# Both batches skewed through two attentions, the tail in token halves, and narrower scores in attention 2

## The chip, the cores and the metric

One NeuronCore of one Trainium2 chip runs the whole program. TensorE (PE) multiplies, VectorE (DVE), ScalarE (ACT) and GpSimd (POOL) work elementwise, SyncE (SP) issues the DMAs. The time is device microseconds for one execution, and lower is better. The kernel before takes 354.4 us, the median of three runs (354.09 to 357.5).

## The reference

Four conditioned blocks run one after the other on x of shape (2, 512, 128), two batches of 512 tokens with 16 heads of 8 channels:

```python
def block0(x, c):   # linear attention: softmax over q's channels and over k's tokens
    xn = layer_norm(x); q, k, v = xn@Wq+bq, xn@Wk+bk, xn@Wv+bv
    y = softmax(q, channels) @ (softmax(k, tokens).T @ v)
    return x + c * (silu(layer_norm(y)*(1+scale)+shift) @ out_W + out_b)
def block1(x, c):   # two gated MLPs, hidden sizes 128 and 256
    x = x + g1 * (gelu(mod(ln(x))@w1 + b1) @ w2 + b2)
    return x + g2 * (gelu_tanh(mod(ln(x))@w3 + b3) @ w4 + b4)
def block2(x, c):   # attention with rotary positions, then an MLP of 512
    q, k = rope(xn@Wq), rope(xn@Wk)
    x = x + g1 * (softmax(q@k.T * 8**-0.5) @ (xn@Wv)) @ Wo
    return x + g2 * (gelu(mod(ln(x))@W1) @ W2)
def block3(x, c):   # cosine attention with a bias of 512 x 512, then an MLP of 512
    q, k = q/|q| * exp(min(scale_mul, log 100)), k/|k|
    x = x + g1 * (softmax(q@k.T + bias) @ v) @ proj_w.T + ...
    return x + g2 * (gelu_tanh(mod(ln(x))@fc1) @ fc2 + b)
```

## The kernel before

Activations lie transposed, 128 channels on the partitions and (batch, token) on the columns, so every dense step is a `128x512` product per batch. PSUM has eight banks of 512 columns. Every engine runs its own list of instructions, written out in order by hand in the functions of `build` (`@block.tensor`, `@block.vector` and so on), and waits on semaphores; an instruction that waits holds up all that is written after it on its engine. fp32 products are two instructions each.

Each normalisation (`norm`) is a chain: `center` on PE (L391), square on ACT (L1067), `variance` on PE (L396), Ln and Exp on ACT (L1076, L1078), one or two steps on DVE (L746, L749 or L751). `update` (L763) is the gated residual. An MLP is `mlp_first` (L412), a gelu on ACT (`mlp`, L1088) and `mlp_second` (L420). Both batches go through each stage before the next one starts.

Queries and keys of an attention are split into a high and a low part (rows of fp32r), written to DRAM scratch by SP (`send`, L319 and L323), and read back in groups of four heads (`stage`, L335 and L340): head j of a group has 32 rows, at partitions 32j. There are 8 groups of 4 heads (NG), 4 key tiles each, so 128 score products (NE).

Attention 1 (block 2) needs each query's maximum first. A pass of 64 pairs (`max_product` L489 on PE, `maximum` L839 on DVE) runs 13 pairs ahead of the waves (`wave`): a pair of scores (L504), two exponentials (L1184), and every second wave the `values` of four heads (L544). Group maxima go back as a row of the query operand (`turn_max` L515, `m_row` L1134, `stage_m` L346). Score banks are a ring of three.

Attention 2 (block 3) needs no pass where a bound on the logits holds (`by_bound` chooses; here it does): `score` (L527) multiplies all 128 rows against keys that are zero outside their head's 32 rows, ACT takes two banks at a time (L1169), DVE multiplies four heads by exp(bias) in one instruction (L908, 32 of them, n = 0 to 31), and PE forms the values. Score banks are a ring of three pairs, the exponentials' buffer `prob` holds 16 heads. After every 8 n the sums of a pair of groups are inverted, spread and multiplied in (`turn_sums`, `invert`, `widen`, `spread`, `normalise`).

After each attention come `project` (L623), the residual, a norm and the MLP. The bias's maxima, shift and exponential (L928 to L956, L1163) are computed in attention 1's last waves and ahead of attention 2. POOL fills constants and adds gate times bias to the residual (`biased`, L1273).

## Time and profile before

| | |
|---|---|
| median of 3 runs | 354.4 us |
| profiled execution, time | 351.12 us |
| profiled execution, span of the core | 349.3 us |
| PE, DVE, ACT, POOL busy | 83%, 65%, 65%, 7% |
| mean granted clock of TensorE | 0.936 of full speed |
| DMA engines, mean | 74 GB/s |

The span runs from the first to the last instruction; the profiled execution's time is 1.8 us more. A stretch's row gives what each engine was busy in it. PE's busy share is high nearly everywhere, because ends of its pipelined matmuls are modelled, so it doesn't name the bound by itself; the waits and the chain that ended last do.

### The profile page before, as it was taken

What the parts mean: (1) busy time and instruction counts of PE and PEld (TensorE: products, weight loads), DVE (VectorE), ACT (ScalarE), POOL (GpSimd) and SP (SyncE); (2) the same over time, 40 slices, a digit from 0 to 9 for tenths busy, and PEclk for the clock granted to TensorE, in tenths of its full rate; (3) what the DMA queues carried; (4) which work ended last, traced back from release to release, by engine and by line L of the source; (5) the groups of instructions that cost most, each with busy time, mean ns of one, the idle gap of its engine ahead of it and who ended that gap; (6) DMA issues with size and microseconds to landing.
All of it is one profiled execution on the core that took longest, in us unless ns stands there. A gap on an engine that the chain in (4) does not pass through costs nothing.

```text
span 349.3 us, 3981 instructions
## 1 busy us (share of the span) xinstructions
PE 288.5 (83%) x1388; PEld 120.4 (34%) x1390; DVE 225.9 (65%) x259; ACT 228.8 (65%) x353; POOL 24.5 (7%) x23
## 2 busy tenths in 40 slices
PE   8789989836687787777779979873999999997886
PEld 3556523412222222222222323332434444453332
DVE  2873231779979878979943210274999999994201
ACT  5558676330268888887876275478989898882280
POOL 9400330000000000000000001100000000000300
PEclk9999899975569999999987999996999999999999
DMA  7931900057402210220000000016842210000001
GB/s 231 423 144 27 334 1 0 12 147 249 136 0 64 62 44 21 62 61 6 3 3 0 2 0 0 0 45 195 280 142 61 62 57 6 0 2 0 0 1 67
DMA packets 11657, 25.75 MB, mean 74 GB/s; under 512 B 1968, under 2 KB 2096, under 8 KB 11120
## 3 DMA queue, kind: packets, MB, share of 16 engines
q1 hardware_dynamic: 11632, 25.43, 21.9%
q8 instruction: 13, 0.21, 0.3%
q14 instruction: 12, 0.10, 0.1%
HBM read 18.48 MB, written 8.91 MB: 78 GB/s over the span
## 4 chain that ended last, share of the span: by engine, by line
PE 45%; DVE 30%; ACT 14%; issue 5%; DMA 2%; SPq 2%; ACTq 0%; DVEq 0%
DVE prob L908 20%; PE ps L504 9%; PE ps L544 7%; PE ps L420 5%; ACT prob L1184 5%; PE ps L412 4%; PE ps L391 4%; PE ps L396 4%; DVE mx L839 3%; ACT lnv L1076 2%; PE ps L381 1%; ACT rstd L1078 1%; ACT mrow L1134 1%; DMA kg<-split_k 1%; PE ps L623 1%
## 5 line engine op out<-in xcount | busy, mean ns | idle before, releaser
L1184 ACT ACTIVATE prob<-ps 128x512 f32<-128x512 f32 x128 | 70.0, 595 | 25.0 <-PE ps L504 22.9
L839 DVE TENSOR_REDUCE mx<-ps 128x2 f32<-128x1024 f32 x64 | 76.8, 1221 | 13.3 <-PE ps L489 13.3
L908 DVE TENSOR_TENSOR prob<-prob,bias_k 128x2048 f32<-128x2048 f32 x32 | 70.9, 2281 | 3.6 <-ACT prob L1169 3.6
L544 PE MATMUL ps<-prob,vx 128*32 128x512 f32 x512 | 70.2, 622 | 1.3 <-DVE prob L908 1.0
L1169 ACT ACTIVATE prob<-ps 128x1024 f32<-128x1024 f32 x64 | 62.1, 1032 | 7.9 <-PE ps L527 5.2
L504 PE MATMUL ps<-qg,kg 32*128 32x512 f32 x128 | 34.3, 523 | 23.7 <-ACT prob L1184 20.8
L527 PE MATMUL ps<-qg,kg 128*128 128x512 f32 x128 | 41.2, 441 | 5.8 <-DVE vx L801 5.6
L489 PE MATMUL ps<-kg,qg 32*128 32x512 f32 x128 | 36.5, 578 | 10.2 <-DMA kg<-split_k 5.9
L1273 POOL TENSOR_SCALAR state_b<-state,gate_b 128x512 f32<-128x512 f32 x10 | 15.9, 1601 | 304.1 <-DVE state L763 304.0
L504 PEld LDWEIGHTS ps<-qg,kg 32*128 32x128 f32 x128 | 13.7, 194 | 63.4 <-ACT prob L1184 47.6
L527 PEld LDWEIGHTS ps<-qg,kg 128*128 128x128 f32 x128 | 22.4, 198 | 34.6 <-ACT prob L1169 20.6
L412 PE MATMUL ps<-xm,weights 128*128 128x512 f32 x44 | 20.7, 605 | 5.7 <-DVE xm L751 3.8
L763 DVE SCALAR_TENSOR_TENSOR state<-ps,gate,state_b 128x512 f32<-128x512 f32 x10 | 7.5, 751 | 24.4 <-PE ps L420 20.3
L751 DVE SCALAR_TENSOR_TENSOR xm<-ps,ln_a,rstd 128x512 f32<-128x512 f32 x10 | 7.5, 751 | 23.9 <-ACT rstd L1078 23.9
L1067 ACT ACTIVATE sq<-ps 128x512 f32<-128x512 f32 x16 | 9.5, 594 | 19.9 <-PE ps L391 19.9
L420 PE MATMUL ps<-hid,weights 128*128 128x512 f32 x44 | 20.1, 595 | 0.0
L1076 ACT ACTIVATE lnv<-ps,weights 128x512 f32<-128x512 f32 x16 | 10.9, 683 | 13.3 <-PE ps L396 13.3
L489 PEld LDWEIGHTS ps<-kg,qg 32*128 32x128 f32 x128 | 13.4, 210 | 15.8 <-DVE mx L839 8.8
L544 PEld LDWEIGHTS ps<-prob,vx 128*32 128x32 f32 x512 | 10.4, 109 | 23.1 <-issue 10.2
L396 PE MATMUL ps<-sq,weights 128*128 128x512 f32 x32 | 16.7, 623 | 1.6 <-ACT sq L1067 1.6
L391 PE MATMUL ps<-state,weights 128*128 128x512 f32 x28 | 16.6, 699 | 1.0 <-DVE state L763 1.0
L1088 ACT ACTIVATE hid<-ps,hid_b 128x512 f32<-128x512 f32 x22 | 13.8, 691 | 1.3 <-PE ps L412 0.9
(162 smaller groups left out, 297.8 us busy)
## 6 DMA issues: line engine op xcount, KB each, us to landing
qg<-split_q SPq DMA_DIRECT2D x16, 256.0 KB, 2.7
kg<-split_k SPq DMA_DIRECT2D x64, 64.0 KB, 2.3
weights<-weights_in SPq DMA_DIRECT2D x1, 2052.0 KB, 14.2
weights<-weights_in SPq DMA_DIRECT2D x1, 1536.0 KB, 9.7
bias_k<-bias_by_key SPq DMA_DIRECT2D x1, 1024.0 KB, 17.6
weights<-bias_by_query SPq DMA_DIRECT2D x1, 1024.0 KB, 4.8
split_q<-rows_q SPq DMA_DIRECT2D x2, 512.0 KB, 7.3
split_k<-rows_k SPq DMA_DIRECT2D x2, 512.0 KB, 8.2
```

Of the source, the lines that this page charges most:

```text
L391: mm(ps[:, b, :], center_w, src[:, b, :], start=True, stop=True).then_inc(s_xc, 1)
L396: mm(ps[:, 2 + b, :], ones, sq[:, b, :], start=True, stop=True).then_inc(s_var, 1)
L412: mm(ps[:, 4 + c % 4, :], w(w1, j * P), xm[:, b, :], start=True, stop=True).then_inc(s_m1, 1)
L420: return mm(ps[:, b, :], w(w2, j * P), hid[:, j, b, :], start=(j == 0), stop=(j == nb - 1))
L489: mm(ps[:, max_bank(p) + u, :], qg[i % RING][rows, qt * P:(qt + 1) * P], kg[i % RING][rows, j, :], start=True, stop=True).then_inc(s["a_sc ...
L504: mm(ps[:, score_bank(v, e), :], kg[i % RING][rows, j, kt * P:(kt + 1) * P], qg[i % RING][rows, :], start=True, stop=True).then_inc(s["b_r ...
L527: mm(ps[:, score_bank(v, e), :], kg[i % RING][:, j, kt * P:(kt + 1) * P], qg[i % RING][:], start=True, stop=True).then_inc(s["b_raw"], 1)
L544: last = mm(ps[SP * j:SP * (j + 1), out_bank(v, i // 2), :], vx[:, i, kt, j, :], prob_of(4 * n + j), start=(i % 2 == 0 and kt == 0), stop= ...
L839: V.tensor_reduce(dst, ps[:, max_bank(p):max_bank(p) + 2, :], AX.X, ALU.max).then_inc(s["a_max"], 1)
L908: V.tensor_tensor(four, four, bk_sb[kt].unsqueeze(1).to_broadcast([P, HG, T]), ALU.mult).then_inc(s["dv_biased"], 1)
L1169: A(prob[:, 2 * n % NPROB:2 * n % NPROB + 2, :], ps[:, 2 * n % ring:2 * n % ring + 2, :], ACT.Exp).then_inc(s["b_exp"], 2)
L1184: A(prob_of(e), ps[:, score_bank(v, e), :], ACT.Exp).then_inc(s["b_exp"], 1)
```

## The change

It reorders the work of the two batches, moves steps between engines and removes some DMAs from the path. By place:

- **Front.** The query bias of block 0 is added by PE (a product of ones and the bias row, accumulated) instead of by DVE. Only 6 of 11 hidden-bias products stay ahead of the first MLP. The bias preparation of attention 2 (maxima, shift, flag, and its exponential into a new buffer `bk_exp`) moves from attention 1's last waves to block 1's MLPs.
- **First operands.** The first group's query and key operands of each attention are built on chip: `first_operand` replicates 8 x 4 rows by a product with a selection matrix, ACT or DVE rounds it, DVE subtracts. The first `stage` from DRAM is gone; scores of group 0 use `kfirst`.
- **Attention 1.** Only batch 0 is prepared ahead of the first maxima. Batch 1's four products stand between the first max pairs (`second_batch`), ACT copies them out, and POOL does their rotary step, split and low parts (10 instructions). Products of zeros (`keep_warm`) are added in the pass. In waves 52 to 62 PE, ACT and DVE also do batch 0's projection, residual, norm 5 and the first two MLP products.
- **Between the attentions.** `between_attentions` finishes batch 0's MLP, norm 6, query, key and values, and interleaves batch 1's projection, norm 5 and first MLP products.
- **Attention 2.** Batch 1's second MLP products, norm 6, query, key and values stand between the scores of groups 0 to 2; batch 0's projection, norm 7 and two MLP products stand in the second half. POOL does the high and low parts. Scores use the head's 32 rows (operands at partitions 32j) except in groups 2 and 3; in groups 4 and 5 four stand together. Score banks are two pairs instead of three, except in groups 4 and 5.
- **Tail.** Batch 1's last sums, spread, projection, norm 7 and MLP go in two halves of 256 tokens, beside batch 0's remaining MLP (`last_batch`); the output of batch 1 is two DMAs.

```diff
+                    def batch0_under_waves(h):
+                        first = NE // 2 - LAG // 2
+                        if h == first + 1:
+                            pe.wait_ge(s["a_max"], NE // 2 - 1)
+                            project(0, 0)
...
+                        if h == first + 3:
+                            center(5, 0)
...
+                        if h in (first + 9, first + 11):
+                            mlp_first(2, 0, (h - first - 9) // 2)
...
-                        mm(ps[:, score_bank(v, e), :], kg[i % RING][:, j, kt * P:(kt + 1) * P], qg[i % RING][:],
+                        rows = slice(0, P) if i in (2, 3) else slice(SP * j, SP * (j + 1))
+                        keys = kg[i % RING][:, j, :] if i in (2, 3) else keys_of(i, j)
+                        mm(ps[:, score_bank(v, e), :], keys[:, kt * P:(kt + 1) * P], qg[i % RING][rows, :],
...
+            def first_operand(a, t):
+                src = ((xn[0:SP, 0, :], junk[0][0:SP, :]), (xn[0:SP, 0, :], qs[0:SP, 0, :]))[a][t]
+                pe.wait_ge(att[a]["qf"], t + 1)
+                mm(ps[:, ((2, 3), (4, 5))[a][t], :], wt["select"][0:SP, :], src,
+                   start=True, stop=True).then_inc(att[a]["selected"], 1)
...
+                            if n == 0:
+                                values(0, 3)
+                                update(4, 1, s_m2, 4)
+                            if n == 3:
+                                norm(6, 1)
+                            if n == 5:
+                                clamp(1, 0)
+                            if n == 6:
+                                clamp(1, 1)
+                                scaled(1, 0)
+                            if n == 9:
+                                scaled(1, 1)
+                            if n == 11:
+                                for g in range(GB):
+                                    values(1, g)
...
+                            if n == 22:
+                                update(5, 0, att[1]["proj"], 0)
+                            if n == 27:
+                                norm(7, 0)
...
+            s = att[1]
+            for b in range(B):
+                biased_batch(5, b)
+                for t in range(2):
+                    high(s, b, t, (xn, qs)[t][:, b, :])
+                    low(s, b, t, (xn, qs)[t][:, b, :])
```

**Attention 1's last waves, on PE.** Before, the last waves hold scores (`qg,kg`), values (`prob,vx`), one product of sums and the two bias products:

```order
L544 MATMUL ps<-prob,vx 32x512 x4
L504 MATMUL ps<-qg,kg 128x512 x2
L571 MATMUL ps<-osb,weights 128x512
L504 MATMUL ps<-qg,kg 128x512 x2
L544 MATMUL ps<-prob,vx 32x512 x4
L504 MATMUL ps<-qg,kg 128x512 x4
L544 MATMUL ps<-prob,vx 32x512 x4
L504 MATMUL ps<-qg,kg 128x512 x4
L544 MATMUL ps<-prob,vx 32x512 x4
L504 MATMUL ps<-qg,kg 128x512 x2
L599 MATMUL ps<-diag,weights 128x512
L601 MATMUL ps<-over_all,weights 128x1
```

Now the same waves carry batch 0's projection (`hid`), centring (`state`), variance (`sq`) and MLP products (`xm`):

```order
L698 MATMUL ps<-hid,weights 128x512
L611 MATMUL ps<-qg,kg 128x512 x2
L457 MATMUL ps<-sq,weights 128x512
L611 MATMUL ps<-qg,kg 128x512 x2
L665 MATMUL ps<-prob,vx 32x512 x4
L435 MATMUL ps<-warm 128x512
L611 MATMUL ps<-qg,kg 128x512 x2
L475 MATMUL ps<-xm,weights 128x512
L611 MATMUL ps<-qg,kg 128x512 x2
L665 MATMUL ps<-prob,vx 32x512 x4
L611 MATMUL ps<-qg,kg 128x512 x2
L475 MATMUL ps<-xm,weights 128x512
```

The bias products are gone from the waves, and seven full-width products and three of zeros stand there.

**Between the attentions, on PE.** Before, after attention 1's projections, the list is the MLP of both batches and then queries, keys and values:

```order
L412 MATMUL ps<-xm,weights 128x512 x7
L420 MATMUL ps<-hid,weights 128x512 x5
L391 MATMUL ps<-state,weights 128x512
L420 MATMUL ps<-hid,weights 128x512
L396 MATMUL ps<-sq,weights 128x512
L420 MATMUL ps<-hid,weights 128x512 x2
L391 MATMUL ps<-state,weights 128x512
L396 MATMUL ps<-sq,weights 128x512
L647 MATMUL ps<-xm,weights 128x512 x2
L649 MATMUL ps<-weights,xm 128x128 x4
L657 MATMUL ps<-xc,weights 128x512
```

Now it holds batch 0's chain with batch 1's pieces in its gaps (`osb` is the last product of sums, `hid` with L698 the projection, L534 query and key, L527 the first operands):

```order
L483 MATMUL ps<-hid,weights 128x512 x4
L692 MATMUL ps<-osb,weights 128x512
L452 MATMUL ps<-state,weights 128x512
L457 MATMUL ps<-sq,weights 128x512
L698 MATMUL ps<-hid,weights 128x512
L452 MATMUL ps<-state,weights 128x512
L534 MATMUL ps<-xm,weights 128x512
L457 MATMUL ps<-sq,weights 128x512
L534 MATMUL ps<-xm,weights 128x512
L550 MATMUL ps<-xc,weights 128x512
L550 MATMUL ps<-sq,weights 128x512
L475 MATMUL ps<-xm,weights 128x512 x2
```

Batch 1's second MLP products (`hid`, 4 of them) have left this stretch for attention 2.

**Attention 2's start, on DVE.** Before, the multiplications by exp(bias) run without a break until the first reciprocal:

```order
L908 TENSOR_TENSOR prob<-prob,bias_k 128x2048 x13
L864 RECIPROCAL inv<-ps 128x32
L908 TENSOR_TENSOR prob<-prob,bias_k 128x2048 x3
L873 TENSOR_TENSOR hid<-osb,ps 128x512
L908 TENSOR_TENSOR prob<-prob,bias_k 128x2048 x5
```

Now:

```order
L1281 TENSOR_TENSOR prob<-prob,bias_k_exp 128x2048
L1133 TENSOR_TENSOR vx<-ps,weights 128x16x8
L1075 SCALAR_TENSOR_TENSOR state<-ps,gate,state 128x512
L1281 TENSOR_TENSOR prob<-prob,bias_k_exp 128x2048 x3
L1058 SCALAR_TENSOR_TENSOR xn<-ps,ln_a,rstd 128x512
L1061 TENSOR_SCALAR xm<-xn,ln_b 128x512
L1281 TENSOR_TENSOR prob<-prob,bias_k_exp 128x2048 x2
L1142 TENSOR_SCALAR lnv<-ps 128x512
L1281 TENSOR_TENSOR prob<-prob,bias_k_exp 128x2048
L1142 TENSOR_SCALAR rstd<-ps 128x512
L1103 TENSOR_TENSOR xn<-xn,lnv 128x512
L1281 TENSOR_TENSOR prob<-prob,bias_k_exp 128x2048 x3
```

Batch 1's residual, norm, clamp and scaling stand between the multiplications.

## Rows read from the trace of the kernel before

**Rows 1.** Page, part 4: shares of the span in the chain that ended last.

```profile
DVE prob L908 20%; PE ps L504 9%; PE ps L544 7%; PE ps L420 5%; ACT prob L1184 5%; PE ps L412 4%; PE ps L391 4%; PE ps L396 4%; DVE mx L839 3%; ACT lnv L1076 2%; PE ps L381 1%; ACT rstd L1078 1%; ACT mrow L1134 1%; DMA kg<-split_k 1%; PE ps L623 1%
```

**Rows 2.** Windows: stretch, length, busy us (count) PE PEld DVE ACT POOL; PEclk, DMA share, GB/s.

```profile
0.00:62.51 62.51, 55.35 (x209) 28.81 (x210) 27.34 (x61) 39.60 (x58) 18.23 (x19) 0.97 0.43 162
62.51:78.76 16.25, 10.29 (x38) 5.28 (x37) 11.88 (x20) 5.17 (x14) 0.00 (x0) 0.87 0.32 89
78.76:92.99 14.23, 9.60 (x26) 3.55 (x27) 14.16 (x15) 0.59 (x1) 0.00 (x0) 0.50 0.61 198
92.99:102.08 9.09, 6.74 (x33) 2.14 (x34) 7.14 (x8) 5.43 (x10) 0.00 (x0) 0.51 0.15 55
102.08:170.10 68.02, 50.80 (x398) 15.51 (x402) 58.36 (x59) 55.66 (x105) 0.00 (x0) 1.00 0.14 41
170.10:192.20 22.10, 18.09 (x90) 5.25 (x89) 11.05 (x23) 15.72 (x30) 0.00 (x0) 0.85 0.01 2
192.20:244.58 52.38, 40.94 (x109) 18.07 (x111) 17.37 (x32) 31.60 (x51) 3.12 (x2) 0.94 0.14 40
244.58:317.03 72.45, 71.22 (x417) 30.80 (x416) 72.45 (x38) 62.56 (x68) 0.00 (x0) 0.99 0.23 74
317.03:349.30 32.27, 25.46 (x75) 10.96 (x76) 6.14 (x9) 12.46 (x18) 3.12 (x2) 1.00 0.05 18
```

**Rows 3.** Timeline, front part: start us, us, engine, line; idle before and releaser in brackets.

```profile
13.45 0.68 DVE L982 TENSOR_TENSOR qs<-ps,weights 128x512 f32<-128x512 f32 x1
...
43.23 1.49 ACT L1088 ACTIVATE hid<-ps,hid_b 128x512 f32<-128x512 f32 x2 [0.42 <-PE ps L412]
...
45.13 1.61 DVE L763 SCALAR_TENSOR_TENSOR state<-ps,gate,state_b 128x512 f32<-128x512 f32 x2 [2.75 <-PE ps L420]
```

**Rows 4.** Groups by line: the reduction over the query bias, and a reciprocal of 64 columns.

```profile
L928 DVE TENSOR_REDUCE bmax<-weights 128x4 f32<-128x2048 f32 x1 | 2.3, 2276 | 0.0
...
L994 DVE RECIPROCAL qsum<-qsum 128x64 f32<-128x64 f32 x2 | 1.1, 553 | 0.1
```

**Rows 5.** Timeline, the start of attention 1's maxima.

```profile
77.93 0.80 PE L489 MATMUL ps<-kg,qg 32*128 32x512 f32 x4 [5.92 <-DMA kg<-split_k]
```

**Rows 6.** Timeline: values and scores at the two clock levels.

```profile
98.20 1.94 PE L544 MATMUL ps<-prob,vx 128*32 128x512 f32 x8
...
105.35 1.07 PE L544 MATMUL ps<-prob,vx 128*32 128x512 f32 x8
...
106.35 0.50 PE L504 MATMUL ps<-qg,kg 32*128 32x512 f32 x2
```

**Rows 7.** Timeline: GpSimd (POOL) beside VectorE.

```profile
0.71 5.29 POOL L1261 MEMSET kg<- 128x2048 f32 x3 [0.29 <-POOLq L1379]
...
4.27 1.75 DVE L964 COPY ln_a<-weights 128x2 f32<-128x2 f32 x1
...
222.04 1.56 POOL L1273 TENSOR_SCALAR state_b<-state,gate_b 128x512 f32<-128x512 f32 x1 [3.94 <-DVE state L763]
...
222.64 0.49 DVE L749 TENSOR_SCALAR xm<-xn,ln_b 128x512 f32<-128x512 f32 x1
```

**Rows 8.** Timeline, between the attentions: one step of each kind.

```profile
206.43 1.28 ACT L1088 ACT_TABLE_LOAD   x1
...
207.73 2.42 ACT L1088 ACTIVATE hid<-ps,hid_b 128x512 f32<-128x512 f32 x4
...
218.33 1.12 PE L396 MATMUL ps<-sq,weights 128*128 128x512 f32 x2
```

**Rows 9.** Timeline, attention 2: four 128-row scores.

```profile
250.15 1.20 PE L527 MATMUL ps<-qg,kg 128*128 128x512 f32 x4
```

**Rows 10.** Page, part 5: the multiplications by exp(bias).

```profile
L908 DVE TENSOR_TENSOR prob<-prob,bias_k 128x2048 f32<-128x2048 f32 x32 | 70.9, 2281 | 3.6 <-ACT prob L1169 3.6
```

**Rows 11.** Timeline, the tail: the last MLP's products.

```profile
329.91 1.13 PE L412 MATMUL ps<-xm,weights 128*128 128x512 f32 x2 [1.21 <-DVE xm L751]
...
338.94 7.03 PE L420 MATMUL ps<-hid,weights 128*128 128x512 f32 x16
```

More of the change, by code:

```diff
@@ L831, in softmax @@
+                    for g in range(3):
+                        values(0, g)
                 def softmax(v):
@@ L1354 @@
     qkv = d["L3_cond_qkv_w"].T
+    select = np.zeros((P, P), f)
+    for row in range(SP):
+        select[row, ROLES * row:ROLES * row + SHIFT_ROLE] = 1
     parts = {
```

1014 lines of the change are left out of this document (733 added, 281 removed).

## The prediction

> **What bounds it now.** I read the shares of the chain that ended last first [rows 1]: DVE's multiplication by exp(bias) has 20%, and the rest is spread over short PE and ACT steps. So one stretch is bound by an engine and the others by one step waiting for the next. The windows [rows 2] say which. In attention 2's loop DVE is busy 72.45 of 72.45 us: 32 multiplications of 2.28 us [rows 10]. PE is nearly as full (71.2). Between the attentions 52.38 us pass with ACT busy 31.6 and DVE 17.4: a serial chain that both batches go down one after the other. The tail's 32.27 us are of the same kind. Attention 1's waves are latency-bound (DVE 58, ACT 56 of 68 us). The last waves (22.10 us, clock 0.85) have DVE half idle, and ahead of the first maxima PE waits 5.92 us for the keys to come back from DRAM [rows 5].
>
> **The change, part by part.** All against the profiled execution (span 349.3, time 351.12 us).
>
> *Front, −1.6.* Two additions of 0.68 us leave DVE's path, PE's product takes their place [rows 3]. Five hidden-bias products go off PE, but ACT waited only 0.42 us there, which is what they can give. The bias maxima (2.28 us [rows 4]) go under DVE's 2.75 us of waiting for the second product [rows 3]; the cover has 0.5 us to spare, and all of the preparation laid bare would cost about 5.
>
> *First operands and one batch ahead, −5.3.* The 16.25 us ahead of the first maximum lose the 5.92 us round trip, and DVE (11.88 busy) does one batch's rotation instead of two. Back comes a selection product (1.12 us, as an fp32 product [rows 8]), a rounding 0.6 and a subtraction 0.75. Removed 5.9 + 1.9, added 2.5.
>
> *The maximum pass, +2.4.* Batch 1's products stand between pairs. A full-width product is 0.88 us (7.03 for 8 [rows 11]), and 14.16 of 14.23 us are DVE's already; PE then becomes later by about 2.0 over four products. POOL's rotation may hold small DVE steps, +0.8; keeping the clock up gives −0.4.
>
> *First waves, −1.1.* Six waves take 9.09 us at clock 0.51, and values and scores shrink from 1.94 to 1.07 at full clock [rows 2, 6]. The zero products may hold the clock; latency remains, so I take 8.0.
>
> *Last waves, +3.* Seven full-width products (6.2 us), three of zeros and ACT's square and root enter; the bias products (about 1.9) leave, and the slower clock of this stretch (0.85 [rows 2]) costs about 3. DVE's reciprocal of 512 columns is not in the trace: 64 columns take 0.55 [rows 4], so 8 of those give 4.4 above, one plain step 0.7 below; I take 3.3. It lies in DVE's idle half. Nothing hidden and nothing given back would be 6.2, 0.9 of zeros and 1.5 of ACT, +8.6; less 1.9 and 3 that is 3.7, and I take 0.7 as hidden.
>
> *Between the attentions, −24.4.* I count from the last exponential to DVE's first multiplication. Only batch 0 is needed, and its projection, norm and first products are done. The chain, cumulative, with steps of rows 8 (fp32 product with handover 1.2; ACT or DVE step 0.65 to 0.8 [rows 3, 7]): last values and table load 2.0; four gelus 4.4; last second product 5.4; residual 6.3; centring 7.6; square 8.6; variance 9.8; batch 1's projection in the list 10.6; root 11.4; norm 12.7; query and key products, square, block sums 17.8; clamp 18.6; root 19.9; scaling 20.6; selection 22.4; rounding and subtraction 24.0; first score 24.8; two exponentials (62.56/68 = 0.92 each [rows 2]) 27.2. I take 28. Under it ACT also does two table loads (1.28) and batch 1's four gelus (2.42), done by 24.9: cover for them is 0 to 1 us.
>
> *Attention 2's loop, +13.7.* DVE is the bound, so each step it gains counts whole: values 0.9, two residuals 1.5, two norms 1.9, two clamps 1.3, two scalings 1.3 (6.9, with handovers 7.2). PE gets some 16 products of 0.88 (14–15 us); it gives back the scores' difference: four 128-row scores take 1.20 [rows 9], two 32-row ones 0.50 [rows 6], and where neighbours stand in other rows I take 0.65 less per n, 24 times, 15 us. That cancels, but in single places PE is late for DVE: +3.5, of it 1.5 at the start and 1.6 in groups 2 and 3, which have 128-row scores and two bank pairs. POOL gets six high and low parts. Its step is 1.56 us for one input [rows 7]. Below, they cost DVE nothing (the 0.49 us step inside POOL's 1.56 is as long as ever); above, DVE waits for each whole (6 × 1.56 = 9.4), as a copy of two columns does that starts inside POOL's memset and ends with it, after 1.75 us [rows 7]. Memset and multiplication are both long; DVE's operation here has two inputs from the same memory, as the copy has not. I take 3.0, a third. If batch 1's parts are late the stage for group 4 is, and with it PE's scores.
>
> The Trainium skill ("SBUF — State Buffer", Who interferes with whom) says that DVE and GpSimd share one pair of ports as an exclusive lock, and that the loser waits for the whole instruction. By that rule each of POOL's six operations would stand whole on DVE; the trace agrees with it beside the memset and not beside the row at 222.64 (0.49 us). By the latter row the loop's term would be 10.7, by the rule 20.1.
>
> *Tail, −10.6.* From 317.03 to the last residual 29.7 us pass: 12.9 to the first MLP product, 9.0 to the first second product, 7.0, and 0.8 [rows 2, 11]. With halves of 256 columns (a step about 0.6 of the whole) that overlap, and batch 0's norm already done, I estimate 8.6, 5.5, 4.5 and 0.5, with the table load inside: 19.1. PE then has 14 products, 12.3 us, so it isn't the bound.
>
> Sum: −1.6 −5.3 +2.4 −1.1 +3 −24.4 +13.7 −10.6 = −23.9. Profiled that is a span of about 325 and a time of 327; against the median of the runs shown (354.4, 3.3 above the profiled one), 330.5.
>
> **The rivals.**
> 1. *GpSimd holds DVE for its whole operation.* For it: the copy in rows 7. Against it: 222.64 in the same rows. Loop +6.4 more, rotation in attention 1 +2: **339**.
> 2. *The work doesn't hide.* The lists run in order, so a PE product that waits for ACT holds all scores behind it. Last waves +8.6 instead of 3, stalls in the loop 10 instead of 3.5: 330.5 + 5.6 + 6.5 = **342.6**. For it: PE is at 71.2 of 72.45 in the loop. It has a second form: batch 1's ten POOL steps in attention 1 must each be under about 2.1 us, or the maxima's row of batch 1 comes late; at 3 us each 8 us late, **338**. Against: attention 1's waves have 10 us of slack in DVE and 12 in ACT [rows 2].
> 3. *The pieces fit better*: no POOL wait, stalls of 1, last waves even: 330.5 − 3 − 2.5 − 2 = **323**.
> 4. *Slower: half clock in attention 2.* The change makes the loop's scores 32-row products, and the pass and the first waves, made of such products, ran at 0.50 and 0.51 [rows 2]. With values at 1.94 and four scores side by side at about 0.9 (twice 0.50 is the upper bound [rows 6]), PE would need 2.8 us per n against DVE's 2.28 minus gains: about 0.6 × 32 = 19, and 16 added products twice as long, 14 more: **363**. It decides once the half clock covers some three quarters of the loop; at a half it still ends at 347. Against it: 68 us of waves of the same products ran at 1.00, and a PE that falls behind idles less.
>
> **How the numbers follow.** The forecast, with its own range 324 to 337 (POOL's term 0 to 6, stalls 1 to 7, the chain between the attentions ±2), has 0.62; rival 1 0.14; rival 2 0.12; rival 3 0.06; rival 4 0.04; 0.02 I leave to things not thought of. The range, 321 to 343, takes in all but rival 4 and the edges of the others. About 1% is what a measurement of this kernel can tell from no change. Rival 4 gives slower with most of its 0.04, together 0.05; its partly clocked form gives 0.03 within 1%; faster holds the remaining 0.92.
>
> **What the changed profile would show.** First maximum near 73 us, with no DMA wait ahead of it; a gap between max pairs where a 128-row product stands. The last exponential of attention 1 near 190, the first multiplication near 218 (my largest term: if 28 us between them is 35, the forecast is wrong by 7). The loop's last multiplication near 304, with its 32 multiplications at 2.28: a longer one beside a POOL row is rival 1. DVE idle ahead of them with PE scores as releaser is rival 2, PEclk near 0.5 in the loop rival 4. PE must not wait for a DMA ahead of group 4. End of the span near 325. What would make it wrong above all: a stall in an in-order list that I've taken as hidden.

## The result, and the profile after

The changed kernel takes 323.55 us, the median of four runs (322.13 to 324.06); the runs of before beside it have a median of 354.25. The ratio is 0.912, with a 95% interval of 0.905 to 0.919. The profiled execution took 322.13 us with a span of 320.3, 29.0 us less than the one of before; the forecast was 23.9 less. Some executions of a kernel fall into a second state, a few per cent longer at a lower granted clock; ratios and medians here are of the others.

The windows of the changed kernel, cut at the same events as [rows 2] (columns as there):

```profile
0.00:60.73 60.73, 58.10 (x217) 30.09 (x218) 35.88 (x77) 39.62 (x58) 18.15 (x20) 0.97 0.44 168
60.73:71.09 10.36, 9.62 (x34) 4.00 (x33) 7.72 (x12) 4.54 (x10) 2.54 (x2) 1.00 0.34 104
71.09:86.99 15.90, 15.43 (x62) 5.94 (x63) 14.77 (x16) 5.83 (x13) 11.30 (x10) 1.00 0.32 95
86.99:93.76 6.77, 5.07 (x38) 1.73 (x38) 6.70 (x8) 5.43 (x10) 0.00 (x0) 1.00 0.50 183
93.76:161.62 67.86, 50.79 (x398) 15.45 (x402) 58.29 (x59) 55.69 (x105) 0.00 (x0) 1.00 0.14 41
161.62:184.31 22.69, 21.84 (x103) 6.33 (x102) 5.92 (x7) 16.39 (x31) 0.00 (x0) 1.00 0.01 2
184.31:212.89 28.58, 26.59 (x72) 9.88 (x72) 10.43 (x17) 21.25 (x31) 5.26 (x5) 1.00 0.15 46
212.89:296.40 83.51, 78.88 (x457) 28.47 (x456) 82.39 (x52) 72.26 (x84) 22.96 (x6) 1.00 0.19 62
296.40:320.30 23.90, 19.27 (x86) 12.71 (x82) 4.83 (x11) 11.00 (x23) 1.56 (x1) 0.97 0.08 25
```

Granted clock: 1.00 from the first operands to the last multiplication, where before it was 0.50 and 0.51 in the pass and the first waves behind it. VectorE is busy 82.39 of 83.51 us in attention 2's loop, so it is still the bound there; TensorE's 78.88 is not far behind. GpSimd now works 22.96 us in that loop, on six operations. Stretch against stretch:

| stretch | before | after | difference | forecast |
|---|---|---|---|---|
| front | 62.51 | 60.73 | −1.8 | −1.6 |
| first operands, one batch | 16.25 | 10.36 | −5.9 | −5.3 |
| maximum pass | 14.23 | 15.90 | +1.7 | +2.4 |
| first waves | 9.09 | 6.77 | −2.3 | −1.1 |
| waves | 68.02 | 67.86 | −0.2 | 0 |
| last waves | 22.10 | 22.69 | +0.6 | +3 |
| between the attentions | 52.38 | 28.58 | −23.8 | −24.4 |
| attention 2's loop | 72.45 | 83.51 | +11.1 | +13.7 |
| tail | 32.27 | 23.90 | −8.4 | −10.6 |
| sum | 349.30 | 320.30 | −29.0 | −23.9 |

(The stretch of first waves holds five waves in both kernels, not six as the prediction counted.)

**Between the attentions**, timeline of the changed kernel: the table load behind the last exponential, the four gelus, batch 0's residual, its query, the first operand, the first exponentials, the first multiplication.

```profile
184.33 1.28 ACT L1518 ACT_TABLE_LOAD   x1
...
186.12 2.42 ACT L1502 ACTIVATE hid<-ps,hid_b 128x512 f32<-128x512 f32 x4
...
190.81 0.75 DVE L1075 SCALAR_TENSOR_TENSOR state<-ps,gate,state 128x512 f32<-128x512 f32 x1 [12.37 <-PE ps L483]
...
203.36 0.75 DVE L1099 SCALAR_TENSOR_TENSOR xn<-ps,weights,lnv 128x512 f32<-128x512 f32 x1
...
208.58 0.75 DVE L1111 SCALAR_TENSOR_TENSOR kfirst<-osb,weights,ps 128x512 fp32r<-128x512 f32 x1
...
210.85 3.91 ACT L1657 ACTIVATE prob<-ps 128x1024 f32<-128x1024 f32 x4
...
212.89 2.29 DVE L1281 TENSOR_TENSOR prob<-prob,bias_k_exp 128x2048 f32<-128x2048 f32 x1 [2.46 <-ACT prob L1657]
```

The forecast chain had the gelus end at 4.4 us (here 4.2: 186.12 + 2.42 − 184.31), the residual at 6.3 (7.3), the query's scaling at 20.6 (19.8), the last subtraction at 24.0 (25.0) and the first multiplication at 28 (28.6). The links are steps of the kinds that [rows 8] show.

**Attention 2's loop**, timeline: VectorE's multiplications beside GpSimd's cast, its subtraction of two operands, and its addition to the residual.

```profile
233.40 8.20 DVE L1281 TENSOR_TENSOR prob<-prob,bias_k_exp 128x2048 f32<-128x2048 f32 x3
233.51 2.65 POOL L1837 CAST hid<-xn 128x512 fp32r<-128x512 f32 x1 [11.60 <-DVE xn L1103]
...
236.24 3.20 POOL L1832 TENSOR_TENSOR hid<-xn,hid 128x512 fp32r<-128x512 f32 x1
...
274.48 5.65 POOL L1820 TENSOR_SCALAR state_b<-state,gate_b 128x512 f32<-128x512 f32 x1 [26.33 <-DVE state L1075]
```

The three multiplications at 233.40 take 2.73 us each instead of 2.28. GpSimd's addition, 1.56 us with one short VectorE step beside it [rows 7], takes 5.65 here. Each engine's operations grow beside the other's; the runs with more and with fewer GpSimd operations, below, test whether one causes the other. The multiplications' group on the page:

```profile
L1281 DVE TENSOR_TENSOR prob<-prob,bias_k_exp 128x2048 f32<-128x2048 f32 x32 | 74.0, 2354 | 2.9 <-ACT prob L1657 2.8
```

The multiplications take 2354 ns in the mean, 73 ns more than in [rows 10]: 32 of them make 2.3 us. The idle time ahead of them is 2.9 us, of which 2.5 stand ahead of the first and belong to the stretch before.

### The profile page after: what moved, and what is told of

Its sections match the earlier page's. It is cut to its first block and busy times, and to the rows that moved or that the text cites. A ratio compares the mean times of both kernels' runs of the same rounds, so it can differ in the third digit from the quotient of the medians.

```text
span 320.3 us, 4120 instructions
## 1 busy us (share of the span) xinstructions
PE 285.6 (89%) x1455; PEld 114.6 (36%) x1455; DVE 226.9 (71%) x255; ACT 232.0 (72%) x361; POOL 61.8 (19%) x44
## 2 busy tenths in 40 slices
DMA packets 10618, 23.98 MB, mean 75 GB/s; under 512 B 1697, under 2 KB 2081, under 8 KB 10081
## 5 line engine op out<-in xcount | busy, mean ns | idle before, releaser
L1165 DVE TENSOR_REDUCE mx<-ps 128x2 f32<-128x1024 f32 x64 | 76.8, 1222 | 10.3 <-PE ps L596 10.3
L1281 DVE TENSOR_TENSOR prob<-prob,bias_k_exp 128x2048 f32<-128x2048 f32 x32 | 74.0, 2354 | 2.9 <-ACT prob L1657 2.8
L611 PE MATMUL ps<-qg,kg 32*128 32x512 f32 x112 | 27.9, 488 | 16.8 <-ACT prob L1686 15.7
L1820 POOL TENSOR_SCALAR state_b<-state,gate_b 128x512 f32<-128x512 f32 x8 | 16.6, 2082 | 79.5 <-DVE state L1075 54.5
L644 PE MATMUL ps<-qg,kg 32*128 32x512 f32 (+1 forms) x112 | 26.9, 478 | 3.5 <-ACT prob L1657 2.1
L1854 POOL TENSOR_SCALAR state_b<-state,gate_b 128x512 f32<-128x512 f32 x2 | 7.2, 3608 | 114.6 <-DVE state L1075 114.6
L611 PEld LDWEIGHTS ps<-qg,kg 32*128 32x128 f32 x112 | 11.1, 181 | 50.6 <-ACT prob L1686 38.3
L596 PE MATMUL ps<-kg,qg 32*128 32x512 f32 x112 | 28.0, 495 | 0.3
L644 PEld LDWEIGHTS ps<-qg,kg 32*128 32x128 f32 (+1 forms) x112 | 11.3, 183 | 30.8 <-ACT prob L1657 19.1
L483 PE MATMUL ps<-hid,weights 128*128 128x512 f32 x36 | 17.3, 603 | 0.1
L435 PE MATMUL ps<-warm 128*128 128x512 bf16 x47 | 15.6, 426 | 1.7 <-DVE warm L1051 1.2
L1075 DVE SCALAR_TENSOR_TENSOR state<-ps,gate,state 128x512 f32<-128x512 f32 x4 | 3.0, 751 | 19.2 <-PE ps L483 12.4
L1483 ACT ACTIVATE lnv<-ps,weights 128x512 f32<-128x512 f32 x15 | 10.3, 687 | 5.2 <-PE ps L457 5.2
```

What stands on the lines that cost most here:

```text
L483: return mm(ps[:, branch_bank(k, b), :], w(w2, j * P), hid[:, j, b, :], start=(j == 0), stop=(j == nb - 1))
L596: mm(ps[:, max_bank(p) + u, :], qg[i % RING][rows, qt * P:(qt + 1) * P], keys_of(i, j), start=True, stop=True).then_inc(s["a_score"], 1)
L611: mm(ps[:, score_bank(v, e), :], keys_of(i, j)[:, kt * P:(kt + 1) * P], qg[i % RING][rows, :], start=True, stop=True).then_inc(s["b_raw"], 1)
L644: mm(ps[:, score_bank(v, e), :], keys[:, kt * P:(kt + 1) * P], qg[i % RING][rows, :], start=True, stop=True).then_inc(s["b_raw"], 1)
L1165: V.tensor_reduce(dst, ps[:, max_bank(p):max_bank(p) + 2, :], AX.X, ALU.max).then_inc(s["a_max"], 1)
L1281: V.tensor_tensor(four, four, bk_exp[:, kt, :].unsqueeze(1).to_broadcast([P, HG, T]), ALU.mult).then_inc(s["dv_biased"], 1)
```

## The experiments

Each run's stretches are cut at the same events. In this table the pass reaches to the first exponential, 0.5 to 0.8 us later than above, and the last waves begin with the last row of maxima handed to TensorE. Where an edit doesn't reach, pass, last waves, the stretch between and the loop repeat within 0.1 us from run to run (the loop of the run without zeros excepted), the waves within 0.8 and the tail within 1. What lies ahead of the first maximum took 71.1 to 75.5 us with the same instructions, so whole times differ more than some edits do, and the two differences ahead of it in the table above (−1.8 and −5.9) are less certain than the others. The stretches, each from one profiled execution, are what the edits are judged by. The last column is a median of two to four executions, and of one where an asterisk stands.

| run | pass | waves | last waves | between | loop | tail | median us |
|---|---|---|---|---|---|---|---|
| before | 15.03 | 76.57 | 21.82 | 52.40 | 72.44 | 32.28 | 354.25 |
| after | 16.43 | 74.36 | 22.43 | 28.58 | 83.51 | 23.90 | 323.55 |
| no zeros | 21.82 | 76.54 | 22.13 | 28.60 | 86.29 | 24.69 | 330.42 |
| parts off GpSimd | 16.38 | 74.57 | 22.42 | 28.59 | 83.24 | 23.94 | 323.12 |
| only low parts off GpSimd | 16.43 | 74.86 | 22.44 | 28.58 | 83.51 | 23.96 | 324.71* |
| 128-row scores | 16.37 | 74.35 | 22.44 | 28.57 | 87.32 | 24.00 | 328.54 |
| 32-row scores | 16.37 | 74.35 | 22.42 | 28.58 | 83.47 | 22.92 | 322.95 |
| batch 0 behind the waves | 16.38 | 74.36 | 17.87 | 44.54 | 83.49 | 23.68 | 336.00 |
| norm 7 behind the loop | 16.41 | 74.64 | 22.41 | 28.59 | 82.51 | 33.16 | 330.74 |
| eight more, two inputs | 16.39 | 74.47 | 22.44 | 28.58 | 91.34 | 24.14 | 333.33* |
| eight more, one input | 16.44 | 74.55 | 22.42 | 28.58 | 86.17 | 24.75 | 325.91* |
| before with zeros | 20.71 | 74.86 | 21.86 | 52.39 | 72.45 | 32.25 | 355.64 |
| one output DMA | 16.38 | 74.71 | 22.41 | 28.59 | 83.51 | 24.02 | 325.26 |
| batch 0's tail cut | 16.43 | 75.10 | 22.42 | 28.58 | 83.51 | 23.98 | 322.90* |

### Do the products of zeros hold the clock?

```diff
-                            if v == 0 and p > 5:
-                                keep_warm(2, 0 if p < 10 else 1)
-                        if v == 0:
-                            keep_warm(2, 1)
...
-                            if v == 0 and h in (1, 2):
-                                keep_warm(2, out_bank(v, 0))
...
-                    keep_warm(1, (7, 0, 1, 2)[n])
...
-                    keep_warm(8, 7)
```

(and the three in the last waves; the last line is eight products of zeros ahead of the first pair of maxima)

> The changed kernel without its products of zeros in attention 1 (ahead of the first maximum, between the pairs of maxima, in waves 1 and 2 and in the last waves); the computation is the same. Theory A (the zeros hold TensorE's clock, and the clock is what the first and last waves gain by): the pass and the first five waves run again at a granted clock near 0.5, as rows 2 show of before; the five waves go from 6.8 us back to about 9, the last waves from 22.7 us to about 24, the pass is unchanged or 0.5 us shorter; span 320.3 + 3 = about 323.5. Theory B (batch 1's products between the pairs and batch 0's in the last waves are enough to hold it): clock stays at 1.00, time the same within 1 us, about 320. Theory C (the zeros only stand in the way): 1 to 2 us faster, 318.5.

Windows of this run: the pass and the waves.

```profile
74.03:95.85 21.82, 18.52 (x46) 6.93 (x46) 15.68 (x16) 5.83 (x14) 11.27 (x10) 0.58 0.27 80
95.85:172.39 76.54, 56.76 (x426) 17.37 (x430) 64.80 (x68) 61.35 (x116) 0.00 (x0) 0.95 0.16 50
```

Theory A holds in kind: the clock is 0.58 in the pass and 0.95 in the waves. Its price was far off: the pass takes 5.4 us more, since batch 1's products now stand in it and TensorE (18.52 busy) is late at this clock: VectorE is busy 15.68 of the 21.82 us and waits the other 6.1 for scores, where in the changed kernel 1.1 us are idle. The waves take 2.2 more. The last waves don't need the zeros at all (22.13 against 22.43). The execution that these windows show took 335.85 us and the other three 329.19 to 333.05, so the sizes hold for this one alone. The loss of clock is in all four, 0.936 to 0.943 in the mean where the changed kernel's four have 0.988 to 0.995. The loop's 2.8 us more, with the same instructions, may belong to this execution only, and nothing is read from them.

The other way round, the zeros alone in the kernel before:

```diff
                             for u in range(2):
                                 max_product(p, u)
+                            if v == 0:
+                                keep_warm(2, 2)
...
+                            if v == 0 and h in (1, 2):
+                                keep_warm(2, 7)
```

> The kernel before, with two products of zeros behind each of the 13 pairs of maxima ahead of the waves and two each in waves 1 and 2: the one part of the change that holds the clock, alone. Theory A (VectorE bounds the pass, and the clock matters only in the first waves): the pass at a granted clock near 1.00 stays within 0.7 us of 15.0, the waves go from 76.6 to about 74.4, the span falls by 2 to 3 us, and the last waves are as before. Theory B (the zeros add to TensorE's list): pass 2 us longer, net nothing. Theory C (the clock would have risen anyway): nothing moves.

Windows: up to the first maximum, the pass, the waves.

```profile
66.18:79.08 12.90, 7.28 (x30) 4.08 (x29) 10.64 (x18) 3.85 (x12) 0.00 (x0) 0.86 0.38 107
79.08:99.79 20.71, 20.36 (x58) 5.34 (x57) 15.85 (x15) 0.59 (x1) 0.00 (x0) 0.59 0.42 143
99.79:174.65 74.86, 55.68 (x430) 17.09 (x434) 64.84 (x67) 61.34 (x116) 0.00 (x0) 1.00 0.14 43
```

The pass runs at 0.59 in spite of the zeros, TensorE is busy 20.36 of 20.71 us, and it takes 5.7 us more; the waves gain 1.7. In all the kernel is 1% slower (ratio 1.010, interval 1.006 to 1.015). That is theory B in kind, at nearly three times its price. Parts of the same windows: ahead of the first maxima, in the pass, and at its end.

```profile
76.00:78.00 2.00, 0.00 (x0) 0.00 (x0) 1.12 (x2) 1.15 (x5) 0.00 (x0) 0.50 0.73 246
79.50:94.00 14.50, 14.50 (x36) 3.58 (x34) 10.95 (x11) 0.00 (x0) 0.00 (x0) 0.50 0.55 187
96.00:98.00 2.00, 2.00 (x11) 0.67 (x10) 1.46 (x2) 0.59 (x1) 0.00 (x0) 0.99 0.01 2
```

The clock had fallen before the pass began, while TensorE waited 5.62 us for the keys (5.92 in the kernel before [rows 5]). From 79.5 to 94 us TensorE was busy all of the time, and the clock stayed at 0.50 until 96 us: the zeros cost their length at half speed and came too late for the pass, and only the waves had their gain. In the changed kernel that wait is gone, and the clock doesn't fall here; without the wait but also without zeros it falls too (the run above). So neither holds the clock alone. That the missing wait and the zeros are enough together is my reading: the changed kernel also has batch 1's products in the pass, which this run lacks.

### What does GpSimd cost VectorE?

Batch 1's high parts to ScalarE and its low parts to VectorE:

```diff
+                    A(qh[t][:, 1, :], (xn, qs)[t][:, 1, :], ACT.Copy).then_inc(att[1]["hi"], 1)
+                    V.tensor_tensor(ql[t][:, 1, :], (xn, qs)[t][:, 1, :], qh[t][:, 1, :].bitcast(F32),
+                                    ALU.subtract).then_inc(s["lo"], 1)
...
-                for t in range(2):
+                for t in range(2 if b == 0 else 0):
                     high(s, b, t, (xn, qs)[t][:, b, :])
                     low(s, b, t, (xn, qs)[t][:, b, :])
```

> The changed kernel with batch 1's high and low parts of attention 2 taken from GpSimd: ScalarE makes the two high parts, VectorE the two low parts (0.68 us each). Theory A (GpSimd delays VectorE's long multiplications only in part): the four POOL operations of 2.6 to 3.2 us leave, the multiplications beside them fall from up to 3.4 us to 2.28, which gives back 2.3 us, and VectorE gains 1.4 us of subtractions: the loop goes from 83.5 to about 82.6 us, span about 319.4. Theory B (each GpSimd operation blocks VectorE whole, four times 1.3 to 1.6 us, 5 to 6 us): loop about 79.5, span about 316.5. Theory C (the longer multiplications have another cause, such as TensorE's reading of the same buffer): the loop grows by the 1.4 us, span about 321.7.

The mean multiplication falls to 2.296 us (1.9 us in all), VectorE gains 1.4 us, and the loop is 0.3 us shorter: theory A in kind, where it says 0.9. With the low parts alone on VectorE:

```diff
                     high(s, b, t, (xn, qs)[t][:, b, :])
-                    low(s, b, t, (xn, qs)[t][:, b, :])
+                    if b == 0:
+                        low(s, b, t, (xn, qs)[t][:, b, :])
```

> The changed kernel with only batch 1's two low parts of attention 2 moved from GpSimd to VectorE; the high parts stay on GpSimd. Theory A (a two-input operation of GpSimd beside VectorE's multiplications costs it about 0.95 us, a one-input one 0.3): VectorE gains 1.4 us of subtractions and gets 1.9 back, multiplications of 2.30 us in the mean, loop about 83.0. Theory B (each kind costs the same, 0.45): multiplications 2.32 in the mean, loop about 84.0.

Groups of the page, first of the run with both parts moved, then of the one with the low parts:

```profile
L1290 DVE TENSOR_TENSOR prob<-prob,bias_k_exp 128x2048 f32<-128x2048 f32 x32 | 72.4, 2296 | 3.1 <-ACT prob L1677 3.1
```

```profile
L1290 DVE TENSOR_TENSOR prob<-prob,bias_k_exp 128x2048 f32<-128x2048 f32 x32 | 72.9, 2314 | 2.9 <-ACT prob L1669 2.8
```

From 2354 to 2314 are 1.3 us for two subtractions, 0.6 each; from 2314 to 2296 are 0.6 us for two casts, 0.3 each. The loop stays at 83.51, as VectorE's own 1.4 us of subtractions use up what it gets back. In both numbers the run lies between the two theories. To tell the kinds apart, eight more operations of GpSimd, of either kind, behind batch 1's parts.

```diff
+            for n in range(8):
+                if n:
+                    gp.wait_ge(s_extra, n)
+                G.tensor_tensor(wt["cos"], bk_sb[0], bk_sb[1], ALU.add).then_inc(s_extra, 1)
```

> The changed kernel with eight more GpSimd additions of two 128x512 fp32 operands from the SBUF, written to a spare place, after batch 1's low parts, so beside VectorE's multiplications from about 248 us on. Theory A (a partial hindrance: GpSimd's four operations cost VectorE about 1.8 us, 0.45 each, in the runs so far): the loop grows by about 3.6 us to 87, each operation of GpSimd takes about 3.2 us, a multiplication beside it about 2.6. Theory B (a lock for the whole instruction of 1.27 us): eight times 1.27, loop 83.5 + 10 = 93.5. Theory C (no hindrance): loop 83.5, multiplications 2.28.

```diff
+                G.tensor_scalar(wt["cos"], bk_sb[0], 1.0, None, ALU.add).then_inc(s_extra, 1)
```

> As the run with two inputs, but the eight added GpSimd operations are additions of a constant to one 128x512 fp32 operand (1.56 us each where nothing else runs, rows 7). Theory A (the hindrance goes by what GpSimd reads and writes): less than with two inputs, loop about 85.5 to 86.5, and each operation takes up to 5.6 us beside multiplications, as the one for the residual does. Theory B (a lock for the whole instruction): eight times 1.56, loop about 96. Theory C (one input does not hinder VectorE): loop 83.5.

The low part's subtraction where VectorE runs no multiplication, in the changed kernel (two inputs, 1.27 us):

```profile
204.87 1.27 POOL L1832 TENSOR_TENSOR hid<-xn,hid 128x512 fp32r<-128x512 f32 x1
```

The loop of the run with two inputs, then groups of the page, with two inputs and with one:

```profile
215.92:307.26 91.34, 82.19 (x457) 29.27 (x456) 90.25 (x52) 72.62 (x84) 48.69 (x14) 0.94 0.18 57
```

```profile
L1282 DVE TENSOR_TENSOR prob<-prob,bias_k_exp 128x2048 f32<-128x2048 f32 x32 | 81.9, 2598 | 2.9 <-ACT prob L1658 2.9
...
L1866 POOL TENSOR_TENSOR weights<-bias_k 128x512 f32<-128x512 f32 x8 | 25.8, 3219 | 0.6
```

```profile
L1282 DVE TENSOR_TENSOR prob<-prob,bias_k_exp 128x2048 f32<-128x2048 f32 x32 | 76.7, 2436 | 2.9 <-ACT prob L1658 2.9
...
L1866 POOL TENSOR_SCALAR weights<-bias_k 128x512 f32<-128x512 f32 x8 | 21.4, 2678 | 0.6
```

Two inputs: the loop grows by 7.8 us, 0.98 for each operation, all of it in the multiplications (32 times 244 ns). The clock was lower in parts of this loop (0.94), but VectorE is idle for 1.1 us of it as in the changed kernel, so it isn't TensorE that lengthens it. GpSimd's operation then takes 3.22 us, which is one multiplication of 2.28 and 0.94, as if the two engines took turns; how they share an instruction the trace doesn't show. One input: 2.7 us, 0.33 each, and the loop of 86.17 is in the range of that run's theory A, though its operation takes 2.7 us and not 5.6. The 0.45 for either kind, taken from the first runs, was too low for the one and too high for the other, and a whole operation, theory B, is near only for two inputs (0.98 of 1.27).

The Trainium skill ("SBUF — State Buffer", Who interferes with whom) says that a VectorE instruction with two SBUF inputs contends with a GpSimd instruction that reads SBUF, over a shared pair of ports that it calls an exclusive lock. The trace comes near a lock for GpSimd operations of two inputs (0.98 of 1.27 us), and not for those of one, which cost a fifth of their 1.56 us.

### What do the widths of the scores do?

```diff
-                        rows = slice(0, P) if i in (2, 3) else slice(SP * j, SP * (j + 1))
-                        keys = kg[i % RING][:, j, :] if i in (2, 3) else keys_of(i, j)
+                        rows = slice(0, P) if i >= 1 else slice(SP * j, SP * (j + 1))
+                        keys = kg[i % RING][:, j, :] if i >= 1 else keys_of(i, j)
```

> The changed kernel with 128-row scores in groups 1 and 4 to 7 too (group 0 keeps its 32 rows), so that only the width of the scores is undone. Theory A (the narrow scores pay for the added products, TensorE would else be the bound): four scores take 1.20 us instead of 0.50 to 0.90, 20 times about 0.5 us: 10 us more on an engine that is busy 78.9 of 83.5 us; the loop becomes bound by TensorE and grows by 5 to 9 us, span 326 to 329. Theory B (VectorE is the bound and has all the slack it needs): the loop stays within 1 us of 83.5, span 320 to 321.

```profile
215.88:303.20 87.32, 85.24 (x457) 35.68 (x456) 82.70 (x52) 72.95 (x84) 18.93 (x6) 1.00 0.19 60
```

TensorE is busy 85.24 of 87.32 us, VectorE's idle time grows from 1.1 to 4.6 us, and the loop by 3.8: theory A, with less than its lower bound of 5. With 32 rows in groups 2 and 3 too (`i < 0` in both lines):

> The changed kernel with 32-row scores in groups 2 and 3 as well. Theory A (VectorE bounds the loop, 1.1 us of idle left in it): nothing moves, span 320 within 1 us, with TensorE less busy and its clock at 1.00. Theory B (TensorE was late in groups 2 and 3): 1 to 2 us faster, 318.5. Theory C (rival 4 of the prediction: with less work in wide products the clock falls there): granted clock below 0.9 in the stretch of groups 2 and 3, some multiplications wait for scores, 2 to 5 us slower, 322 to 325.

```profile
244.50:264.50 20.00, 17.90 (x118) 6.51 (x110) 20.00 (x15) 15.28 (x18) 5.16 (x2) 0.83 0.40 126
214.51:297.98 83.47, 77.31 (x457) 26.12 (x456) 82.40 (x52) 71.92 (x84) 22.96 (x6) 0.96 0.19 63
```

The clock is 0.83 in the mean of 20 us, as theory C says, but VectorE is busy 20.00 of these 20.00 us: the loop's 83.47 is theory A's. TensorE had been busy 8.1 of 10 us just ahead of it, with 9.5 in the changed kernel. That the edit brought the clock down is not shown, as it also fell in the loop with eight more two-input operations, whose scores are the changed kernel's. The wide scores of groups 2 and 3 are free, and leaving them out gains nothing.

### What does the work under the waves and in the loop bring?

Batch 0's steps of the last waves behind the last wave:

```diff
-                            if v == 0:
-                                batch0_under_waves(h)
...
                     if a == 0:
+                        for h in range(NE // 2 - LAG // 2, NE // 2 + 6):
+                            batch0_under_waves(h)
                         between_attentions()
```

(on ScalarE, `square(5, 0)` and `root(5, 0)` behind the last exponential)

> The changed kernel with batch 0's steps of the last waves (projection, centring, square, variance, root, two first MLP products, the three zeros) put behind the last wave instead; the same computation. Theory A (my step: they are mostly hidden, at a price of about 3 to 4 us): the last waves fall from 22.4 to about 18.5 us, the stretch between the attentions grows from 28.6 to about 38 (two projections 1.9, residual 0.8, centring 1.2, square 0.65, variance 1.2, root 1.35, norm step 0.8, two first products 1.9), net +5.5, span about 326. Theory B (they are wholly hidden, as the waves wait for latency and not for TensorE): last waves about 22, between 38, net +9, span about 329. Theory C (they hold up the waves by their whole length): last waves about 14 to 15, between 38, net +2, span about 322.

Timeline of this run: batch 0's steps behind the last wave.

```profile
186.14 3.35 DVE L1195 RECIPROCAL junk<-ps 128x512 f32<-128x512 f32 x1
...
187.44 0.60 ACT L1478 ACTIVATE sq<-ps 128x512 f32<-128x512 f32 x1 [5.04 <-PE ps L452]
...
190.26 2.07 PE L698 MATMUL ps<-hid,weights 128*128 128x512 f32 x2 [2.43 <-DVE hid L1204]
...
192.13 1.62 PE L457 MATMUL ps<-sq,weights 128*128 128x512 f32 x2
...
195.98 5.40 PE L475 MATMUL ps<-xm,weights 128*128 128x512 f32 x8 [2.01 <-DVE xm L1063]
```

The last waves fall by 4.6 us, near theory A's 3.9, but the stretch between the attentions grows by 16.0 instead of 9 to 10; net 11.4. Two things that the waves had hidden come out. The reciprocal of 512 columns (3.35 us) holds batch 1's first projection, and batch 0's variance stands behind that one in TensorE's list (its square ends at 188.04, it starts at 192.13). And the gaps let the clock down: four products take 5.40 us where they take 3.5 at full clock (7.03 for eight [rows 11]).

Norm 7 and the first two products of batch 0's last MLP behind the loop:

```diff
-                            if e == 103:
-                                pe.wait_ge(s["b_exp"], 94)
-                                center(7, 0)
-                            if e == 111:
-                                variance(7, 0)
-                            if e == 127:
-                                mlp_first(3, 0, 0)
-                            if e == 131:
-                                mlp_first(3, 0, 1)
...
                     if v == BOUNDED:
+                        pe.wait_ge(s["b_exp"], NE)
+                        center(7, 0)
+                        variance(7, 0)
+                        mlp_first(3, 0, 0)
+                        mlp_first(3, 0, 1)
                         last_batch(s)
```

> The changed kernel with batch 0's norm 7 and its first two products of the last MLP put behind attention 2's last exponential, instead of into its last quarter. Theory A (VectorE bounds the loop, TensorE and ScalarE have slack there): the loop loses only VectorE's norm step, 83.5 to about 82.7; the tail grows by centring 1.2, square 0.6, variance 1.2, root 1.35 and the norm step, less what stands beside batch 1's sums: 23.9 to about 26.5, net +1.8, span about 322. Theory B (the products in the last quarter hold up the scores): the loop falls to about 81.5, net 0 to +1. Theory C (the tail is bound by batch 1's own chain): the tail stays within 1 us of 23.9, net about 0.

Timeline of this run: the norm's root, the products and gelus, and batch 1's copy of its sums (`osb`).

```profile
300.49 0.63 ACT L1480 ACTIVATE rstd<-lnv 128x512 f32<-128x512 f32 x1
...
301.95 3.48 PE L475 MATMUL ps<-xm,weights 128*128 128x512 f32 x4 [2.22 <-DVE xm L1059]
...
304.07 0.69 ACT L1497 ACTIVATE hid<-ps,hid_b 128x512 f32<-128x512 f32 x1 [1.65 <-PE ps L475]
305.48 0.69 ACT L1497 ACTIVATE hid<-ps,hid_b 128x512 f32<-128x512 f32 x1 [0.72 <-PE ps L475]
306.06 0.65 ACT L1717 ACTIVATE osb<-ps 128x256 f32<-128x256 f32 x2
```

The loop gives back 1.0 us, near the norm step on VectorE of theory A; the tail grows by 9.3 us, which none of the three had. ScalarE's list has batch 0's two gelus ahead of the copy of batch 1's sums, so that batch 1's whole chain waits for batch 0's norm and first products: the copy starts 10.3 us behind the last multiplication (306.06 − 295.74), in the changed kernel 2.5 (298.92 − 296.40). An engine's list carries a delay from one batch into the other.

### Where did the tail's forecast go?

Timeline of the changed kernel: the copy of batch 1's last sums, its first MLP products, its second ones, its last residual.

```profile
298.92 0.66 ACT L1724 ACTIVATE osb<-ps 128x256 f32<-128x256 f32 x2 [2.39 <-PE ps L665]
...
309.10 3.62 PE L744 MATMUL ps<-xm,weights 128*128 128x256 f32 x16
...
312.56 3.62 PE L749 MATMUL ps<-hid,weights 128*128 128x256 f32 x16
...
316.21 0.48 DVE L1082 SCALAR_TENSOR_TENSOR state<-ps,gate,state_b 128x256 f32<-128x256 f32 x1 [1.17 <-PE ps L749]
```

Of the 12.7 us from the last multiplication (296.40) to batch 1's first MLP product, is TensorE's work for batch 0 the cause? Batch 0's last six products with 8 columns instead of 512:

```diff
-                        mlp_first(3, 0, 2)
+                        small_first(2)
...
-                        second(0, 0)
+                        small_second(0)
```

> The changed kernel with batch 0's last six MLP products in the tail (two first, four second) cut to 8 of their 512 columns, so that part of batch 0's last MLP is left out; all waits, gelus and batch 1's steps stand as they did. It asks why the stretch up to batch 1's first MLP product took 12.7 us where 8.6 were forecast. Theory A (batch 0's full-width products stand in TensorE's list ahead of batch 1's halves): 6 x 0.88 less 0.1 each leave the list, the tail falls from 23.9 to 20 to 21 us. Theory B (batch 1's own handovers between the engines set it): the tail stays within 1 us of 23.9.

(and the three others alike; part of batch 0's last MLP is left out by this)

Timelines: first of the changed kernel, then of this run, the spreading of batch 1's sums (`junk`) and its projection (`hid`, 256 columns), and of this run also batch 1's first MLP products.

```profile
301.21 1.05 PE L718 MATMUL ps<-weights,junk 128*128 128x128 f32 x8
...
302.96 1.03 PE L724 MATMUL ps<-hid,weights 128*128 128x256 f32 x4
```

```profile
301.55 1.90 PE L718 MATMUL ps<-weights,junk 128*128 128x128 f32 x8 [0.19 <-ACT junk L1724]
...
303.52 1.92 PE L724 MATMUL ps<-hid,weights 128*128 128x256 f32 x4
...
309.56 3.72 PE L744 MATMUL ps<-xm,weights 128*128 128x256 f32 x16 [0.75 <-DVE xm L1237]
```

The tail stays at 23.98, as theory B says, though it isn't a clean proof of it: without batch 0's products the same instructions of batch 1 take 1.90 and 1.92 us instead of 1.05 and 1.03, so the clock has gone down, and that costs about 1.7 us of what the shorter list could have given. The first MLP product comes 12.4 us behind the last multiplication (309.56 − 297.12), and TensorE waits 0.75 us for batch 1's norm step ahead of it, as it doesn't in the changed kernel. What the tail would take with the short list at full clock is open.

One output DMA for batch 1 instead of two:

```diff
-            for c in range(2):
-                sp.wait_ge(s_x, 2 * NUP + c)
-                sp.dma_start(out[:, 1, c * HT:(c + 1) * HT], state[NUP % 2][:, 1, c * HT:(c + 1) * HT]).then_inc(s_out, 16)
+            sp.wait_ge(s_x, 2 * NUP + 1)
+            sp.dma_start(out[:, 1, :], state[NUP % 2][:, 1, :]).then_inc(s_out, 16)
```

> The changed kernel with one output DMA for batch 1 behind the last residual, instead of two halves. From the last residual's end to the span's end there are 3.6 us in the changed kernel and 2.5 us before. Theory A (the two DMAs of the halves queue behind each other): 2.5 to 2.7 us again, tail 23.9 to about 22.9. Theory B (the end is set by the time of one DMA, and the smaller is not quicker): tail within 0.3 us of 23.9. Theory C (a whole batch takes longer): tail 24.3 or more.

Tail 24.02, theory B: one DMA of a whole batch takes as long from the last residual (320.90 + 0.48) to the end (325.1), 3.7 us, as two halves (3.6). Why it was 2.5 us before (the last residual ends at 346.01 + 0.75, the span at 349.30) is not settled by these runs.

## Why the prediction was right, and where it was off

- **The bound, and the largest term.** A serial chain between the attentions that both batches went down: −24.4 forecast, −23.8 measured. The chain of single steps from rows of before was good to 0.6 us in 28.6, with points on the way up to 1.0 us off to either side.
- **Front and first operands.** −1.6 and −1.8, −5.3 and −5.9; no DMA wait stands ahead of the first maximum. Executions of the same instructions differ here by up to 4.4 us, so that these two agree so closely is in part luck.
- **First waves.** The term "so I take 8.0" was mis-sized: 6.77 us for the same five waves (which I had counted as six). I had left half of the gain to latency; at full clock they run at the pace of the later waves.
- **The pass.** +1.7 for +2.4. That "keeping the clock up gives −0.4" undersold it: at the lower clock the same pass takes 5.4 us more (the run without zeros). What I had not seen is that the zeros alone don't hold it, as the zeros in the kernel before show.
- **Last waves.** +0.6 for +3, one of the two largest misses on the good side. Batch 0's steps cost 4.6 us there (22.43 against 17.87), where I had taken 7.9 of 8.6 as not hidden. What leaves, 4 us (21.82 to 17.87), was forecast as 4.9. The reciprocal, forecast at 3.3, took 3.35.
- **Attention 2's loop.** +11.1 for +13.7. Of it VectorE's busy time grows by 9.95 (72.44 to 82.39): the multiplications' busy time by 3.1 (70.9 to 74.0), the added steps by 6.9 (7.2 forecast); idle time is 1.1. The stalls were mis-sized (3.5 forecast, 1.1 measured), and GpSimd's part was about right (3.0 forecast, 2.3 by the mean durations) by luck: I counted six high and low parts at 0.5 each, but the loop has four (two subtractions at 0.6 to 1.0 us, two casts at 0.3) and two additions to the residual, for which about 0.5 us in all are left. What pays for the added products is the width of the scores, as forecast, but with less at stake than the 15 us of the sum: undone outside groups 2 and 3, it costs 3.8 us.
- **Tail.** −8.4 for −10.6. The step that failed is "8.6" us up to the first half's MLP product: it took 12.7 (309.10 − 296.40), nearly as in the kernel before (12.9), so that halves brought next to nothing there. With batch 0's products cut short it was still 12.4, if partly at half clock, so batch 1's own chain of handovers is the likelier cause than TensorE's list; it isn't proved. The next two parts went faster than forecast (3.5 for 5.5, 3.6 for 4.5), and the output took 1.1 us more than before (3.6 for 2.5), which I had set to nothing.
- **The rivals.** What came is rival 3 (323 us), which had 0.06: stalls of 1 and last waves nearly even came true, no hindrance by GpSimd did not. Rival 1 is near for two-input operations alone. Rival 2 had last waves of +8.6 and stalls of 10, and they were +0.6 and 1.1; its second form needed GpSimd steps of 3 us in attention 1, and they took 0.6 to 1.3. For rival 4, the clock stayed at 1.00 in the loop; where it did fall, to 0.83 over 20 us (32-row scores in groups 2 and 3), it cost nothing. The forecast's own range, 324 to 337, missed the median by half a microsecond; the wider one held it.

The misses of the loop (2.6 us) and of the last waves (2.4) are of one kind: I priced work put beside a stage that waits, or beside a full VectorE, too dearly. The tail's (2.2) goes the other way.

## What to carry to other kernels

Where a serial chain runs over two independent halves of the work and no engine is full, count the chain link by link from rows and ask for the second half to be put under another stage: under latency-bound waves, steps cost 4.6 us that took 16 behind them (9 to 10 by the count of rows, the rest from their order in the lists and the lower clock). But the lists run in order, so a step of one half in the wrong place carries its delay into the other (9.3 us for a norm that stood behind the loop). And price GpSimd beside a full VectorE by the inputs of its operations: here 0.98 us for one of 1.27 with two inputs, 0.33 for one of 1.56 with one.

## What the runs showed of the hardware

- In the kernel before with zeros, TensorE waited 5.6 us, and the granted clock was 0.50 from then until 96 us, though TensorE was busy with maxima and products of zeros for all of the 14.5 us from 79.5 on. There the zeros made the pass 5.7 us longer. In the changed kernel, where that wait is gone, it is their absence that costs, 5.4 us in the one execution profiled.
- Beside VectorE's multiplications of 128x2048, a GpSimd operation of two SBUF inputs takes 3.22 us instead of 1.27 and costs VectorE 0.98 us; one of one input takes 2.7 us instead of 1.56 and costs 0.33, and the addition to the residual takes 5.65.
